# The last expert layer of a mixture-of-experts block, turned to move the tokens and placed behind the next queries

**Profile.** How to read it: one execution, slowest core, us unless ns; L and a number is a source line. 1 busy time by engine, 2 the same in 40 slices (tenths; PEclk the granted TensorE clock), 3 DMA queues, 4 the chain that set the end, 5 groups by cost and what they waited for, 6 DMA issues and landing times.

```text
span 145.7 us, 7118 instructions
## 1 busy us (share of the span) xinstructions
PE 129.0 (89%) x3022; PEld 108.7 (75%) x3022; DVE 98.3 (67%) x296; ACT 73.7 (51%) x209; POOL 48.5 (33%) x74
## 2 busy tenths in 40 slices
PE   5979989798859889999999899897998998799991
PEld 4767868687748679768886789686876896688890
DVE  0668465665078779885787578757976778875941
ACT  1223425519652953685458643774369335922820
POOL 7642807522902473042353317131804110020000
PEclk9999999999999999999999999999999999999999
DMA  3544132400000000120012000100010001000111
GB/s 77 122 86 88 2 66 50 92 17 4 0 7 0 4 4 7 37 40 4 4 26 57 4 4 4 28 4 4 0 30 4 0 7 30 4 0 4 30 30 28
DMA packets 12229, 3.69 MB, mean 25 GB/s; under 512 B 9190, under 2 KB 12198, under 8 KB 12198
## 3 DMA queue, kind: packets, MB, share of 16 engines
q1 hardware_dynamic: 12042, 3.15, 11.0%
q10 hardware_dynamic: 156, 0.10, 0.3%
HBM read 2.50 MB, written 0.74 MB: 22 GB/s over the span
## 4 chain that ended last, share of the span: by engine, by line
PE 67%; ACT 10%; issue 10%; DVE 9%; POOL 2%; DVEq 0%; POOLq 0%; ACTq 0%
PE banks L1178 10%; PE banks L1145 8%; PE banks L1319 7%; PE banks L1127 6%; PE banks L1163 6%; PE banks L1094 5%; PE banks L1290 5%; ACT h L520 4%; PE banks L1049 4%; PE banks L1254 3%; DVE omega L745 2%; PE banks L1107 2%; DVE h2w L841 2%; PE banks L1193 2%; ACT h L504 2%
## 5 line engine op out<-in xcount | busy, mean ns | idle before, releaser
L354 POOL TENSOR_TENSOR st<-st,minus_half 109x4 f32<-109x4 f32 x24 | 24.2, 1012 | 70.3 <-DVE st L683 70.3
L745 DVE TENSOR_TENSOR omega<-banks,causal 109x360 f32<-109x360 f32 x32 | 15.7, 527 | 8.5 <-PE banks L1145 8.5
L1178 PE MATMUL banks<-e_t,z_t 128*64 128x65 f32 (+1 forms) x512 | 18.7, 222 | 1.8 <-issue 1.5
L1178 PEld LDWEIGHTS banks<-e_t,z_t 128*45 128x45 f32 (+1 forms) x512 | 16.6, 129 | 3.4 <-issue 3.1
L520 ACT ACTIVATE h<-banks,b_sb 128x180 f32<-128x180 f32 x48 | 17.0, 444 | 0.7 <-PE banks L1254 0.6
L1145 PE MATMUL banks<-qs,s_feat 64*64 64x180 f32 (+1 forms) x256 | 13.2, 321 | 3.6 <-DVE omega L745 1.8
L1319 PE MATMUL banks<-w_w,h2w 64*64 64x64 f32 (+1 forms) x768 | 15.7, 220 | 0.4
L475 ACT COPY z_t<-banks 128x360 f32<-128x360 f32 x32 | 13.4, 486 | 4.7 <-PE banks L1163 4.7
L1319 PEld LDWEIGHTS banks<-w_w,h2w 64*64 64x64 f32 (+1 forms) x768 | 13.7, 126 | 1.9 <-DVE h2w L841 1.3
L504 ACT ACTIVATE h<-banks,b_sb 128x360 f32<-128x360 f32 x24 | 11.9, 559 | 5.4 <-PE banks L1243 5.4
L1163 PE MATMUL banks<-omega,s 45*64 45x180 f32 x256 | 13.3, 321 | 1.5 <-ACT z_t L475 1.2
(11 more groups left out here) (113 smaller groups left out, 219.0 us busy)
## 6 DMA issues: line engine op xcount, KB each, us to landing
xin<-in_x_dram SPq DMA_DIRECT2D x16, 64.0 KB
out_dram<-hbuf SPq DMA_DIRECT2D x16, 45.0 KB, 1.7
w_w<-in_L_ffn_expert_w_dram SPq DMA_DIRECT2D x5, 96.0 KB, 2.6
xin<-in_x_dram SPq DMA_DIRECT2D x15, 28.0 KB
q_w<-in_L_attn_Q_dram SPq DMA_DIRECT2D x2, 128.0 KB, 2.9
e_raw<-in_L_attn_E_dram SPq DMA_DIRECT2D x1, 128.0 KB, 2.7
b_raw<-in_L_ffn_expert_b_dram SPq DMA_DIRECT2D x8, 1.5 KB
tokw_raw<-in_L_tok_W_dram ACTq DMA_DIRECT2D x1, 64.0 KB, 2.2
```

The costliest lines, as they stand in the source:

```text
L354: eng.tensor_tensor(st[0:ROWS, 1, :], st[0:ROWS, 0, :], minus_half[0:ROWS, :], ALU.pow).then_inc(done, 1)
L745: eng.tensor_tensor(omega[0:ROWS, u, par].rearrange("p k h t -> p (k h t)"), om[par][0:ROWS, 0:N], causal[0:ROWS, :], ALU.mult).then_inc(o ...
L1178: done = mm(yb[clip_rows(side), (D + 1) * p:(D + 1) * (p + 1)], z_t[:, i, :, :].rearrange("p c t -> p (c t)")[:, first:first + WIDTH[side] ...
```

**Starting point.**

- median of three runs: 147.99 us (146.44 to 148.98)
- profiled execution: 147.41 us
- span of the profile: 145.7 us
- TensorE (PE) busy: 129.0 us, 89%
- TensorE weight loads (PEld) busy: 108.7 us, 75%
- VectorE (DVE) busy: 98.3 us, 67%
- ScalarE (ACT) busy: 73.7 us, 51%
- GpSimd (POOL) busy: 48.5 us, 33%
- granted TensorE clock: 1.0 of full speed in every stretch
- share of the chain that ended last: PE 67%, ACT 10%, issue 10%, DVE 9%

**Task.**

```python
# x (64, 375, 16): 64 clips; 45 tokens of 64 features for each; 8 heads; 6 experts, the top 2 are used
h = layernorm(patches(x) @ W.T + b) * gamma + beta                   # (64, 45, 64)
s = layernorm(h)
Omega = einsum('bhtj,buj->bhtu', einsum('bti,hij->bhtj', s, Q), s) * tril
h = h + einsum('bhtu,bhui->bti', Omega, einsum('hij,buj->bhui', E, s))
f = layernorm(h)
p = softmax(relu(f @ router_w1 + router_b1) @ router_w2 + router_b2)
top_w, top_i = top_k(p, 2);  weights = softmax(top_w)
h1 = relu(einsum('bsd,edh->bseh', f, expert_w1) + expert_b1)
h2 = relu(einsum('bseh,ehf->bsef', h1, expert_w2) + expert_b2)
expert_out = einsum('bsef,efo->bseo', h2, expert_w3) + expert_b3     # the last expert layer
out = h + sum over the two chosen experts of expert_out * weights
```

**Change tried.** For the first five groups (0 to 4) the last layer is computed by feature: the weights of an expert are the stationary operand and 180 tokens move, 12 products in place of 48, and two bias products in place of four. A new ScalarE copy (`o_copy`) takes the result out of PSUM, and eight products against two stacked identities (`last_tokens`) add the two halves of the contraction and turn the result back to tokens. The whole of it stands behind the next turn's queries. The last three groups keep the old form. The third gate spread of those five groups goes to another bank (`tb`), the bias products wait until it has been read, the expert pairs go in the order 1, 2, 0, with the products of pair 0 later, and `router_hidden` moves behind the first half of `r_products`, in a bank that it gets once the last z copy is done.

```diff
+        stack = sb("stack", [128, D])                     # ident[:, 0:D] + ident[:, D:2*D]
-        h2w = sb("h2w", [128, EXPERTS, GP, 64])
+        h2w = sb("h2w", [128, EXPERTS, GP, T])
+        o_t = sb("o_t", [128, 2, NH])
-        gate_banks = [zb[0], zb[1], om[0]]
+        FEATURED = G - 4
+        def gate_bank(k, e):
+            return zb[e] if e < 2 else tb if k <= FEATURED else om[0]
-        ROUTER_BANKS = [(ring[0], ring[1])] * (G - 2) + [(tb, tb), (om[1], om[1])]
+        ROUTER_BANKS = [(zb[1], zb[1])] * (G - 2) + [(tb, tb), (om[1], om[1])]
+        of_ps = banks[:, OB:OB + 2, 0:GP * GW].rearrange("p q (c t) -> p q c t", t=GW)
+        ot_ps = ring[0][:, 0:GP * D].rearrange("p (a d) -> p a d", a=GP)
...
 ScalarE:
+            def o_copy(k):
+                act.wait_ge(weighted_read[EP - 1], k + 1)
+                if k:
+                    act.wait_ge(o_in_psum, k)
+                eng.copy(o_t[:].rearrange("p q (c t) -> p q c t", c=GP), of_ps[:, :, :, 0:T]).then_inc(o_copied, 1)
...
                     qs_copy(g, 1)
+                o_copy(g - 3)
                     h_feat_copy(k)
-                    for e in range(EP):
-                        h1_relu(k, e)
+                    h1_relu(k, 1)
+                    h1_relu(k, 2)
...
                     z_copy(g, 1)
-                    h2_relu(k, 0)
+                    h1_relu(k, 0)
                     h2_relu(k, 1)
+                    h2_relu(k, 2)
                     z_copy(g, 2)
                     z_copy(g, 3)
-                    h2_relu(k, 2)
+                    h2_relu(k, 0)
                     rh_relu(k)
...
 VectorE (the loop):
                     qs_copy(g, 1)
-                    if g >= 3:
-                        o_add(g - 3)
...
                     mask(g, 1)
+                o_add(g - 3)
...
 TensorE:
             def router_hidden(k):
                 pe.wait_ge(h_feat_made, k + 1)
                 if k < G - 2:
-                    pe.wait_ge(h2_made[0], k + 1)
+                    pe.wait_ge(z_copied[3], k + 2)
...
             def last_biases(k):
+                if k <= FEATURED:
+                    pe.wait_ge(h2_weighted[2], k + 1)
                     pe.wait_ge(a_ready, k + 3)
+                    for half in range(2):
+                        done = mm(of_ps[0:64, half], b3_parts[:, half, :],
+                                  gate_t[:].rearrange("p k (c u) -> p (k c) u", c=2)[:, :, 0:GW],
+                                  start=True, stop=False, skip_group_check=True)
+                    done.then_inc(biases_in_psum, 1)
+                    return
...
             def last_layer(k, e):
+                pe.wait_ge(h2_weighted[e], k + 1)
+                for half in range(2):
+                    for par in range(2):
+                        done = mm(of_ps[top(par), half, :, 0:T], w3_w[top(half), 2 * e + par, :],
+                                  h2w[top(half), 2 * e + par, :, :], start=e == 0 and par == 1, stop=e == EP - 1,
+                                  skip_group_check=True)
+                done.then_inc(weighted_read[e], 1)
+
+            def last_tokens(k):
+                pe.wait_ge(o_copied, k + 1)
+                pe.wait_ge(qs_copied[0][0], k + 4)
+                pe.wait_ge(stack_made, 1)
+                for p in range(GP):
+                    for side in range(2):
+                        half, first = p // 2, T * (2 * (p % 2) + side)
+                        done = mm(ot_ps[clip_rows(side), p, :], o_t[:, half, first:first + WIDTH[side]], stack[:],
+                                  start=True, stop=True)
+                done.then_inc(o_in_psum, 1)
...
             for g in range(3, G - 1):
                 k = g - 1
                 qs_products(g, 0)
                 qs_products(g, 1)
-                last_layer(g - 3, 2)
+                last_biases(g - 3)
+                for e in range(EP):
+                    last_layer(g - 3, e)
                 h_transposes(k)
                 omega_products(g, 0)
-                for e in range(EP):
-                    h1_products(k, e)
+                h1_products(k, 1)
+                h1_products(k, 2)
+                last_tokens(g - 3)
                 omega_products(g, 1)
                 z_products(g, 0)
-                h2_products(k, 0)
+                h1_products(k, 0)
                 h2_products(k, 1)
                 h2_products(k, 2)
                 z_products(g, 1)
-                router_hidden(k)
+                h2_products(k, 0)
                 r_products(g, 0)
+                router_hidden(k)
                 y_products(g + 2)
                 router_logits(k)
                 r_products(g, 1)
                 gate_transposes(k - 1)
                 x_transposes(g + 3)
                 s_transposes(g + 1)
                 for e in range(EP):
                     gate_spread(k - 1, e)
-                last_biases(k - 1)
-                last_layer(k - 1, 0)
-                last_layer(k - 1, 1)
```

More of the change, by code:

```diff
@@ L145, in audio_tower @@
         ob = [tb, yb]
-        gate_banks = [zb[0], zb[1], om[0]]
+        FEATURED = G - 4
+        def gate_bank(k, e):
+            return zb[e] if e < 2 else tb if k <= FEATURED else om[0]
         def x_banks(k):
-            return ZB if 2 <= k <= 4 else RING
+            return ZB if 2 <= k <= 3 else RING
         def x_sides(k):
@@ L217, in audio_tower @@
         h2_made = [sem(f"h2_made{e}") for e in range(EP)]
-        gt_in_psum, gt_copied, biases_in_psum, o_in_psum, o_added = (
-            sem(n) for n in ("gt_in_psum", "gt_copied", "biases_in_psum", "o_in_psum", "o_added"))
+        gt_in_psum, gt_copied, biases_in_psum, o_copied, o_in_psum, o_added, stack_made = (
+            sem(n) for n in ("gt_in_psum", "gt_copied", "biases_in_psum", "o_copied", "o_in_psum", "o_added",
+                             "stack_made"))
         gate_in_psum = [sem(f"gate_in_psum{e}") for e in range(EP)]
         h2_weighted = [sem(f"h2_weighted{e}") for e in range(EP)]
-        weighted_read = [sem(f"weighted_read{e}") for e in range(EP - 1)]
+        weighted_read = [sem(f"weighted_read{e}") for e in range(EP)]
         H2_BANKS = (ring, ob, om)
@@ L383, in normalise_s @@
                                   ALU.mult).then_inc(s_ready, 1)
-            for tile in (h2w[:, :, :, T:64], rh[:, :, T:64], gate_parts[:]):
+            for tile in (rh[:, :, T:64], gate_parts[:]):
                 eng.memset(tile, 0.0).then_inc(cleared, 1)
+            pool.wait_ge(consts, 1)
+            eng.tensor_tensor(stack[:], ident[:, 0:D], ident[:, D:2 * D], ALU.add).then_inc(stack_made, 1)
             pool.wait_ge(w_centred, 1)
@@ L494, in rh_relu @@
                 else:
-                    act.wait_ge(cleared, 7)
+                    act.wait_ge(cleared, 6)
                     act.wait_ge(rest_loaded, REST_LOADED)
@@ L642, in _ @@
             qs_copy(G - 1, 1)
+            o_copy(G - 4)
             h_feat_copy(G - 2)
-            h1_relu(G - 2, 0)
             h1_relu(G - 2, 2)
@@ L650, in _ @@
             l_exp(G - 2)
+            h1_relu(G - 2, 0)
             h1_relu(G - 2, 1)
@@ L824, in make_gate @@
                 else:
-                    dve.wait_ge(cleared, 7)
+                    dve.wait_ge(cleared, 6)
                 whole = gate[0:ROWS].rearrange("p (k q) e -> p k (q e)", k=2).unsqueeze(2).to_broadcast(
@@ L834, in weigh @@
                 dve.wait_ge(gate_in_psum[e], k + 1)
-                if k == 0:
-                    dve.wait_ge(cleared, 7)
-                elif e == EP - 1:
+                if k > FEATURED + 1 and e == EP - 1:
                     dve.wait_ge(o_in_psum, k)
-                else:
+                elif k:
                     dve.wait_ge(weighted_read[e], k)
                 eng.tensor_tensor(h2w[:, 2 * e:2 * e + 2, :, 0:T].rearrange("p e c t -> p (e c) t"),
-                                  gate_banks[e][:, 0:2 * GP * GW].rearrange("p (c t) -> p c t", t=GW)[:, :, 0:T],
+                                  gate_bank(k, e)[:, 0:2 * GP * GW].rearrange("p (c t) -> p c t", t=GW)[:, :, 0:T],
                                   h2[k % 2][:, 2 * e:2 * e + 2, :].rearrange("p e (c t) -> p (e c) t", c=GP),
@@ L847, in o_add @@
                 dve.wait_ge(o_in_psum, k + 1)
+                if k <= FEATURED:
+                    eng.tensor_tensor(h_of(k, D), ot_ps[0:ROWS], h_of(k, D), ALU.add).then_inc(o_added, 1)
+                    return
                 eng.tensor_tensor(h_of(k, D).rearrange("p (q k) d -> p q k d", q=2),
@@ L1004, in _ @@
             qs_copy(G - 1, 1)
-            o_add(G - 4)
             mask(G - 1, 0)
             mask(G - 1, 1)
+            o_add(G - 4)
             pick(G - 3)
@@ L1062, in x_transposes @@
                 pe.wait_ge(x_loaded[k % 3], 64 * (k // 3 + 1))
-                if k >= 5:
-                    pe.wait_ge(l_added, k - 3)
+                if k >= 4:
+                    pe.wait_ge(h2_made[0], k - 3)
                 elif k >= 3:
```

(93 more changed lines are left out.)

**Predicted.** TensorE, busy 89% of the span, bounds the kernel, but VectorE is level where work goes. Added +0.1 to +0.6 us a turn over four or five turns, less earlier VectorE copies, gives about +0.7 us: 148.6 us, range 145.6 to 150.8.

**Effect.** Slower: a run takes 0.72% more time than it did.

| | before | after |
|---|---|---|
| median of 22 executions each | 147.08 us | 148.11 us |
| lowest to highest | 146.35 to 148.98 | 146.98 to 150.37 |
| ratio after to before, 95% interval | | 1.0072 (1.0040 to 1.0104) |
| profiled execution; its span | 147.41; 145.7 us | 147.49; 145.8 us |
| TensorE, VectorE, ScalarE busy | 129.0, 98.3, 73.7 us | 128.3, 97.8, 76.3 us |

The account below looks back on a forecast made before the run.

Parts of the forecast that it names:

- TensorE's saving: Last layer with biases on TensorE: a group falls from 2.44 to 1.93 us, 2.5 us less for five groups.
- The products by feature: Last layer on TensorE: 12 products with 180 columns, taken from twelve of that shape in the second layer, 1.13 us.
- The products back to tokens: Eight TensorE products per group after the last layer, put at half of a group that took 1.10 us: about 0.55 us.
- the biases: Last layer's bias products on TensorE: 0.48 us before, the two new ones put at 0.25 us.
- the two small terms: In a group's last layer on TensorE: products back to tokens, about 0.55 us, and two bias products, 0.25 us.
- The stretch that VectorE sets: First weighing to score products: VectorE runs without pause, 70.63 to 74.52 us, so TensorE's saved microsecond becomes a wait.
- The rest of a turn: Outside VectorE's stretch, TensorE is the limit: token products and new waiting, summed as +0.1 to +0.6 us a turn.
- the token products: Products back to tokens add 0.55 us to the rest of the turn; some 0.2 us fills the wait for the masks.
- waiting for the router's bank: Router's hidden products wait for the last z copies, delayed by a ScalarE ReLU: up to 0.4 us a turn.
- its own rival: VectorE's stretch isn't the limit, and the whole 2.5 us saving stays: 145.4 us; no separate chance given.

**Why the prediction was right in its time and partly wrong in its reasons.**

**The outcome and its main cause.** The change was forecast as slightly slower, and it was, by 0.7% (147.08 to 148.11 us). The main cause lies in the two turns ahead of the loop. The router's hidden products got a bank that is free only after the last z copies, and there, unlike in the loop, they stand directly behind the second expert layer. TensorE idles 1.01 us in each of the two turns. This costs twice. The later start of the hidden products delays the loop by 0.67 us; it is less than the 2.02 us of waiting, as shorter waits behind it shrank. And in about half of the executions (16 of 32) the granted TensorE clock has a mean of only 0.988 or 0.989, and these take another 1.5 us (medians 148.91 and 147.40 us). With the old banks and wait put back for these two groups, and for that the input of one later group in its old banks, the time was 146.44 us, beside 147.95 us of the changed kernel and 147.0 us of the kernel before in the same set. That is 0.9955 of the kernel before (0.9931 to 0.9978), so the rest of the change is a small gain. With this one wait added to the kernel before, and nothing else, the time was 148.49 us beside 147.40 us, 1.0109 of it (1.0061 to 1.0158).

**What loses the clock.** In all kernels with the two open waits together, 23 of 59 executions had a mean clock of 0.989 or less. In those without them (the kernel before in two sets, the one with the old wait put back, the one with the waits filled) it was 3 of 67. In the set that held the changed kernel again, it was 8 of 20 with the waits open (5 of 10 for the changed kernel itself) and 0 of 35 without (25 of the kernel before, 10 with the old wait put back). So the two open waits bring the lower clock. Whether it is TensorE's idleness in them is less sure. Three products of no use in each wait, with the hidden products' bank, wait and order left as changed, gave no such execution in ten, and the score products of turn 3 still began at 59.76 us, not at 59.20. That points to idleness and not to the order. But in the set that held this kernel, those with open waits showed the lower clock in only 4 of 17 executions, and the kernel before, without them, in 3 of 22, so none of ten doesn't settle it. The Trainium skill's page "TensorE: Matmul & The Clock Gate", section "What's actually happening", says that a monitor sets the clock by how busy TensorE has lately been, and that it runs freely and doesn't restart with a kernel. That one and the same program keeps the clock in some executions and loses it in others agrees with that. Where in the span the clock fell isn't shown, because every profiled execution had a clock of 1.0. Nor is it shown whether both waits are needed, or what lowered the clock in the 3 executions without them.

**TensorE's saving.** For a group's last layer with its biases, 2.44 us before and 1.93 us after were forecast. The products by feature took 1.14 us, as forecast (1.13). The products back to tokens took 0.68 us, not 0.55, and the biases 0.39, not 0.25. The sum is 2.21 us, so the saving was 0.23 us a group, less than half of the 0.5 forecast. TensorE's busy time over the whole kernel fell by 0.7 us, from 129.0 to 128.3, in these two profiles, and to 127.7 us in a second profile of the changed kernel; five times 0.23 us is 1.15 us. The step that was off is the size of the two small terms. The products back to tokens were put at half of 16 products that took 1.10 us, but the eight took 0.68 us; the 0.25 us for the biases was an estimate with no row of its own.

**The stretch that VectorE sets.** The prediction said that from the first weighing to the score products TensorE and VectorE are level, so that nothing is saved there. In turn 4 the stretch took 4.00 us before and 4.04 us after, so that came true. But it named VectorE as the one limit, and that was half the matter. With the last layer taken from in front of the queries, TensorE waits about 0.6 us there in turns 4 to 6 for ScalarE's feature copy, and then its own row of products ends last; in turns 3 and 7 the score products begin 0.11 us after VectorE's copies, and VectorE is the limit. With VectorE's comparison moved out of the way the time from turn 3 to turn 6 stayed at 44.4 us, and 0.18 us was gained in turn 7. With ScalarE's copy sooner the wait in front of the queries went, and the score products began 0.11 us behind the end of VectorE's copies instead. Turns 5 and 6 then began 0.3 us sooner, turn 7 only 0.17 us. Two paths within about 0.2 us of each other bound the stretch, and shortening one of them brings little more than that. Shortening both at once wasn't tried.

**The rest of a turn.** The forecast was 0.1 to 0.6 us more for each turn of the loop, from the token products (0.55 us, less 0.2 that fill a wait) and from up to 0.4 us of waiting for the router's bank. These terms add up to 0.35 to 0.75 us, so the sum wasn't made of them alone. The loop got shorter instead: the turns took 15.21, 15.37, 15.30 and 13.92 us before, and 14.92, 14.94, 14.57 and 14.04 us after. From turn 3 to turn 7 that is 1.33 us less. This is the step that failed. The router's wait was at most 0.15 us in the loop, since the first half of the r products now stands ahead of it. The wait of 0.28 us for the masks, once a turn, was gone: the products back to tokens stand there now. And three pauses of 0.26, 0.47 and 0.79 us in front of the second half of the r products, for which the profile names no releaser, were gone too. They came back in the kernel before with the one wait added (1.5 us in three again) and in none of the profiles with the new last layer. Those have a tenth fewer records of products on TensorE (2732 to 2744, not 3022) and another order of them. What makes the pauses wasn't tested.

**Where the harm was put.** The prediction saw the router's new wait, but priced it for the loop, up to 0.4 us a turn, and never for the two turns ahead of it, where the order of TensorE was left alone and the wait is 1.01 us. Its time came out near by luck: harm of about the forecast size (0.7 us forecast, 1.03 us between the medians) stood in another place. It also held the clock for settled, as the profile of before shows 1.0 throughout. Its times of 148.6 and 145.4 us both count from 147.9 us, near the 147.99 us of three executions that was known, where 22 executions gave 147.08 us. And its range began at 145.6 us, above the 145.4 us that it named for its own rival.

**What stays open.** At a full clock the changed kernel's executions have a median of 147.4 us (11 executions), and 147.25 us in the second set (5), some 0.3 us above the medians of before (147.08 and 147.0), while in the two profiles its last VectorE operation ends 0.42 us sooner. Single profiled executions don't settle 0.3 us: that of before (147.41 us) itself lies 0.3 us above its median. Nor does the clock explain every long execution: the kernel before had five at a clock of 1.0 (one of 149.74 us in one set, four from 148.85 to 149.61 us in another), and the kernel with the waits filled one of 148.75 us. What made these long isn't known.

**What to carry to other kernels.**

When a buffer or a wait is changed for all groups, read its cost in the lead-in and the tail as well as in the loop: here the loop's new order hid the new wait, and the unchanged order ahead of it left 1 us open twice. Look at the granted clock and the time of every execution, not only at the profiled one; two heaps with a gap between them say that something is lost in some executions only. Filling a wait with products of no use can tell idleness from order, but a loss that hits some executions only needs many more than ten, in one set with the unfilled kernel. That was not done here. Before work is taken off one engine, look at how far behind the next path is: here it was 0.2 us.

**What the runs showed of the hardware that wasn't expected.**

- With two idle stretches of TensorE of 1.0 us, 14.6 us apart, ahead of the loop, 23 of 59 executions had a mean granted clock of 0.986 to 0.989, and without them 3 of 67. The rest of the same kernels' executions kept 0.995 or more, so one profile at a clock of 1.0 doesn't show that a kernel keeps it.
- The products with 180 moving columns on quarters of the array took 1.15 us for 12, against 2.08 us (1.43 and 0.65) for the 48 with 64 columns: the cost goes neither with their number nor with their columns alone (2160 against 3072).
- The issue of the same final store took 1.28 us in one execution of the changed kernel and 0.80 us in another.
